# A graph-network layer on one core: the first transposes placed behind the threshold products, and last node steps with two first-layer banks and one half normalised by ScalarE

### Which function is being tuned?

```python
def _L0_gnn_ref(h, w, src, dst, W1, b1, W2, b2, U1, c1, U2, c2):
    n = h.shape[0]
    msg_in = jnp.concatenate([h[src], h[dst], w[:, None]], axis=1)
    msg = jax.nn.relu(msg_in @ W1 + b1) @ W2 + b2
    agg = jax.ops.segment_max(msg, dst, num_segments=n)
    deg = jax.ops.segment_sum(jnp.ones((dst.shape[0],), jnp.int32), dst, num_segments=n)
    agg = jnp.where((deg > 0)[:, None], agg, jnp.zeros((), h.dtype))
    upd_in = jnp.concatenate([h, agg], axis=1)
    return jax.nn.relu(upd_in @ U1 + c1) @ U2 + c2

x = _layernorm(x + _L0_gnn_ref(x, edge_weight, src, dst, ...), axis=-1)
```

### Which lines change?

On TensorE the transposes of the first edge step move from ahead of the threshold products to behind them, ahead of the last count. In the last four node steps (`LONE` on) each engine has an order of its own: the second half's first layer goes to the bank `pM`, which edge steps no longer use then; both first-layer products stand ahead of both updates; VectorE treats both residuals ahead of both normalisations; and the first half is normalised by ScalarE, as `z * rstd + offset` with `offset = -mean * rstd` from VectorE. The store waits for both engines. (Declarations of the new tile and semaphores are left out.)

```diff
@@ -242,6 +245,16 @@
         def reused(i):
             return not isinstance(i, int) or i > 0
+
+
+        LONE = STEPS - DELAY
+
+        def lone(i, u):
+            return isinstance(i, int) and R * i + u >= LONE
+
+        def hidden_bank(i, u, b):
+            return pM if b == 1 and lone(i, u) else pHn
+
         HEAD = 2
         LOOP_END = (STEPS - R) // R
         TAIL = STEPS + DELAY - R * LOOP_END
@@ -344,7 +357,11 @@
             def store(i, u):
                 step = R * i + u
-                sp.wait_ge(norm_ok, 2 * step + 2)
+                if lone(i, u):
+                    sp.wait_ge(norm_ok, 2 * LONE + step - LONE + 1)
+                    sp.wait_ge(lone_norm_ok, step - LONE + 1)
+                else:
+                    sp.wait_ge(norm_ok, 2 * step + 2)
                 if isinstance(i, int) and (step + 1) * NB > N:
                     p0, left = divmod(step * NB - (N - NB), G)
                     assert left == 0 and p0 < P
@@ -619,11 +636,14 @@
             def node_hidden(i, u, b):
                 n = 2 * (R * i + u) + b
+                bk = hidden_bank(i, u, b)
+                if isinstance(i, int) and n == 2 * LONE + 1:
+                    pe.wait_ge(agg_ok, STEPS)
                 pe.wait_ge(xnT_ok, n + 1)
-                nc.tensor.matmul(pHn[:, :], u1a[:, :], xnT[:, b, :], start=True, stop=False)
+                nc.tensor.matmul(bk[:, :], u1a[:, :], xnT[:, b, :], start=True, stop=False)
                 pe.wait_ge(lm_ok, n + 1)
                 for j in range(G):
-                    last = nc.tensor.matmul(pHn[:, :].rearrange("p (g j q) -> p j g q", j=G, q=P // G)[:, j],
+                    last = nc.tensor.matmul(bk[:, :].rearrange("p (g j q) -> p j g q", j=G, q=P // G)[:, j],
                                             agw[:, u, b * G + j, 0:D],
                                             lm[:, b * G + j, :].rearrange("p (g q) -> p g q", g=G),
                                             start=False, stop=(j == G - 1))
@@ -643,6 +663,17 @@
             def iteration(i, u):
                 node, node_next = at(i, u, -DELAY), at(i, u, 1 - DELAY)
                 edge_next, edge_past = at(i, u, 1), at(i, u, -1)
+                if real(*node) and lone(*node):
+                    transpose_nodes(*node, 1)
+                    node_hidden(*node, 0)
+                    if real(*edge_past):
+                        edge_share(*edge_past)
+                    node_hidden(*node, 1)
+                    if real(*node_next):
+                        transpose_nodes(*node_next, 0)
+                    node_updates(*node, 0)
+                    node_updates(*node, 1)
+                    return
                 if real(i, u):
                     message_hidden(i, u)
                 if real(*node):
@@ -663,11 +694,11 @@
                     node_updates(*node, 1)
             pe.wait_ge(tables_ok, 2)
-            transpose_edges(0, 0)
             for g in range(len(CUTS)):
                 cut_tiles(g)
                 if g > 0:
                     count_edges(g - 1)
+            transpose_edges(0, 0)
             count_edges(len(CUTS) - 1)
             pe.wait_ge(tables_ok, 3)
             pe.wait_ge(weights_in, 16 * NW)
@@ -728,15 +759,34 @@
             def node_relu(i, u, b):
                 act.wait_ge(n_h, 2 * (R * i + u) + b + 1)
-                nc.scalar.activation(hn[:, b, :], pHn[:, :], ACT.Relu, bias=c1c[:, :]).then_inc(hn_ok, 1)
+                nc.scalar.activation(hn[:, b, :], hidden_bank(i, u, b)[:, :], ACT.Relu, bias=c1c[:, :]).then_inc(hn_ok, 1)
             def root(i, u, b):
                 act.wait_ge(var_ok, 2 * (R * i + u) + b + 1)
                 nc.scalar.activation(std[:, b, :], mv[:, b, :, 1], ACT.Sqrt, bias=eps[:, :]).then_inc(std_ok, 1)
+            def scale_rows(i, u):
+                act.wait_ge(offset_ok, R * i + u - LONE + 1)
+                for g in range(G):
+                    z = on[:, u, g, :]
+                    last = nc.scalar.activation(z, z, ACT.Identity, bias=offset[:, g:g + 1], scale=rstd[:, 0, g:g + 1])
+                last.then_inc(lone_norm_ok, 1)
+
             def iteration(i, u):
                 node, node_next, node_past = at(i, u, -DELAY), at(i, u, 1 - DELAY), at(i, u, -DELAY - 1)
                 edge_next, edge_past = at(i, u, 1), at(i, u, -1)
+                if real(*node) and lone(*node):
+                    node_rows_T(*node, 1)
+                    node_relu(*node, 0)
+                    root(*node_past, 1)
+                    if real(*edge_past):
+                        share_rows(*edge_past)
+                    node_relu(*node, 1)
+                    if real(*node_next):
+                        node_rows_T(*node_next, 0)
+                    root(*node, 0)
+                    scale_rows(*node)
+                    return
                 if real(*at(i, u, R)):
                     gather_rows(*at(i, u, R))
                 if real(i, u):
@@ -1006,6 +1056,11 @@
                 dve.wait_ge(std_ok, n + 1)
                 nc.vector.reciprocal(rstd[:, b, :], std[:, b, :]).then_inc(rstd_ok, 1)
                 dve.wait_ge(rstd_ok, n + 1)
+                if b == 0 and lone(i, u):
+                    nc.vector.scalar_tensor_tensor(out=offset[:, :], in0=mv[:, b, :, 0], scalar=-1.0,
+                                                   in1=rstd[:, b, :], op0=ALU.mult, op1=ALU.mult
+                                                   ).then_inc(offset_ok, 1)
+                    return
                 for g in range(G):
                     last = nc.vector.tensor_scalar(z[:, g, :], z[:, g, :], mv[:, b, g, 0:1], rstd[:, b, g:g + 1],
                                                    ALU.subtract, ALU.mult)
@@ -1013,6 +1068,16 @@
             def iteration(i, u):
                 node, node_next, edge_next = at(i, u, -DELAY), at(i, u, 1 - DELAY), at(i, u, 1)
+                if real(*node) and lone(*node):
+                    if real(*node_next):
+                        match(*node_next, 0)
+                    residual(*node, 0)
+                    residual(*node, 1)
+                    if real(*node_next):
+                        match(*node_next, 1)
+                    normalise(*node, 0)
+                    normalise(*node, 1)
+                    return
                 if real(i, u):
                     running_max(i, u)
                 if isinstance(i, int) and R * i + u == 1:
```

More of the change, by code:

```diff
@@ L139, in build @@
         rstd = sb("rstd", [P, 2, G])
+        offset = sb("offset", [P, G])
         late_i = sb("late_i", [P, 1], i32)
@@ L206, in build @@
         norm_ok = sem("norm_ok")
+        offset_ok = sem("offset_ok")
+        lone_norm_ok = sem("lone_norm_ok")
         iota_ok = sem("iota_ok")
```

### What did one profiled run look like?

One profiled execution on the slowest core, in us unless ns is written; L12 is line 12 of the kernel. 1 busy time (PEld: TensorE's weight loads), 2 busy tenths in 40 slices (PEclk: granted clock), 3 DMA queues, 4 the chain that ended last, 5 costly groups with the idle time before them and its releaser, 6 DMA issues.

```text
span 1161.5 us, 27882 instructions
## 1 busy us (share of the span) xinstructions
PE 1097.6 (94%) x6730; PEld 839.7 (72%) x6730; DVE 1003.6 (86%) x3410; ACT 580.3 (50%) x1275; POOL 766.0 (66%) x795
## 2 busy tenths in 40 slices
PE   1779999999999999999999999999999999999982
PEld 1457777777777777777777777777777777777762
DVE  5548988989999989999999999998999999999884
ACT  0145555555555555555555555555555555555531
POOL 6777777777777776776776766766766767764000
PEclk9899999999999999999999999999999999999997
DMA  6259988988888888888888888888888888888661
GB/s 177 69 140 258 256 244 263 262 242 264 253 245 262 247 251 257 245 248 259 248 244 251 257 251 249 253 254 245 254 258 239 256 258 244 254 255 241 190 174 58
DMA packets 276445, 272.23 MB, mean 234 GB/s; under 512 B 35325, under 2 KB 201239, under 8 KB 276415
## 3 DMA queue, kind: packets, MB, share of 16 engines
q1 hardware_dynamic: 197469, 194.17, 58.0%
q0 software_dynamic: 25088, 51.43, 15.2%
q10 hardware_dynamic: 53858, 26.29, 8.1%
HBM read 194.28 MB, written 77.48 MB: 234 GB/s over the span
## 4 chain that ended last, share of the span: by engine, by line
PE 91%; DVE 4%; ACT 1%; DMA 1%; issue 1%; POOL 1%; SPq 0%; ACTq 0%; DVEq 0%; POOLq 0%
PE pZn L639 15%; PE pHn L626 14%; PE pHn L623 14%; PE pM L607 8%; PE pAU L616 7%; PE pXdH L601 7%; PE pXdH L603 7%; PE pXn L595 7%; PE pZn L637 4%; PE pXs L586 4%; PE pXdH L586 4%; DVE stats L995 1%; DMA xd<-in_x_dram,gi 1%; DVE on L1010 1%; DVE on L991 1%
## 5 line engine op out<-in xcount | busy, mean ns | idle before, releaser
L440 POOL DMA_INDIRECT xs<-in_x_dram,gi x392 | 387.4, 988 | 177.1 <-issue 113.9
L440 POOL DMA_INDIRECT xd<-in_x_dram,gi x392 | 374.1, 954 | 119.6 <-issue 115.6
L626 PEld LDWEIGHTS pHn<-lm,agw 128*128 128x128 f32 x1568 | 205.9, 192 | 93.7 <-issue 93.7
L1010 DVE TENSOR_SCALAR on<-on,mv,rstd 128x128 f32<-128x128 f32 x784 | 221.0, 363 | 7.1
L639 PEld LDWEIGHTS pZn<-u,hn 128*128 128x128 f32 x1568 | 206.0, 192 | 7.2
L707 ACT ACTIVATE h<-h,b1c 128x512 f32<-128x512 f32 x98 | 70.8, 722 | 278.3 <-DVE h L959 278.3
L626 PE MATMUL pHn<-lm,agw 128*128 128x128 f32 x1568 | 206.6, 275 | 0.0
L639 PE MATMUL pZn<-u,hn 128*128 128x128 f32 x1568 | 206.6, 275 | 0.0
L623 PE MATMUL pHn<-xnT,u1a 128*128 128x512 f32 x392 | 200.6, 594 | 0.0
L991 DVE TENSOR_TENSOR on<-pZn,xn 128x512 f32<-128x512 f32 x196 | 135.1, 689 | 52.6 <-PE pZn L639 41.9
L731 ACT ACTIVATE hn<-pHn,c1c 128x512 f32<-128x512 f32 x196 | 134.8, 688 | 87.0 <-PE pHn L626 83.7
(11 more groups left out here) (104 smaller groups left out, 1139.9 us busy)
## 6 DMA issues: line engine op xcount, KB each, us to landing
agw<-agu_d SPq DMA_DIRECT2D x784, 64.5 KB
xn<-in_x_dram SPq DMA_DIRECT2D x98, 512.0 KB
out_dram<-on SPq DMA_DIRECT2D x97, 512.0 KB
agu_d<-agu ACTq DMA_DIRECT2D x98, 258.0 KB
wb<-ws_d SPq DMA_DIRECT2D x98, 256.0 KB
mk<-mask_d SPq DMA_DIRECT2D x98, 128.0 KB
xs<-in_x_dram,gi POOLq DMA_INDIRECT x392
xd<-in_x_dram,gi POOLq DMA_INDIRECT x392
```

The source lines that it names most:

```text
L440: pool.indirect_dma_start(rows[:, u, j, :], None, x[:, :], bass.IndirectOffsetOnAxis(ap=gi[:, u, k, j:j + 1], axis=0)).then_inc(gathered[u ...
L626: last = nc.tensor.matmul(pHn[:, :].rearrange("p (g j q) -> p j g q", j=G, q=P // G)[:, j], agw[:, u, b * G + j, 0:D], lm[:, b * G + j, :] ...
L1010: last = nc.vector.tensor_scalar(z[:, g, :], z[:, g, :], mv[:, b, g, 0:1], rstd[:, b, g:g + 1], ALU.subtract, ALU.mult)
```

### How fast was the old version?

| | us |
|---|---|
| median of 3 runs | 1162.82 (1160.92 to 1163.43) |
| profiled execution, its own time | 1163.21 |
| its span in the trace | 1161.5 |
| TensorE (PE) busy | 1097.6 (94%) |
| VectorE (DVE) busy | 1003.6 (86%) |
| ScalarE (ACT) busy | 580.3 (50%) |
| GpSimd (POOL) busy | 766.0 (66%) |

### Faster or slower?

Change in run time: +0.69%.

The changed kernel takes 1170.25 us (median; 1169.31 to 1171.59) against 1162.41 us before, four runs of each: 1.0069 times as long, 95% interval 1.0052 to 1.0087. It is slower by about 8 us, and the time lies just above the range given. The profiled execution took 1171.59 us, with a span of 1169.8 us against 1161.5 us before.

What follows compares the result with a forecast made beforehand. TensorE was taken to bound the main loop, and a dependence loop through VectorE, ScalarE and TensorE the last four node steps. Opening about 5 us earlier, end about 5 us later, sum near zero: 1164 us, range 1158 to 1170.

Steps and rivals of the forecast that it cites:

- The loop through ScalarE: Last four node steps: ScalarE's scaling ahead of the next step's copy lengthens the dependence loop from 8.91 to about 10.4 us.
- The clock: Late steps: TensorE idles some 4 us each; mean granted clock after such idling early was 0.83; could add a few us.
- The scaling's length: Last node steps: ScalarE's four scalings, taken like VectorE's, put about 1.1 us into the loop.
- The smaller terms of the end: First late step: updates behind the second product, 1 us more; last step: gets back about 0.4 us.
- The opening: VectorE's wait for the first threshold product shrinks from 7.51 to about 0.7 us; first edge step starts about 5 us earlier.
- The rival that was named: 1159 us: scalings take half, the end loses only about 3 us, the opening keeps 6.8 us; chance of faster 0.24.

### Why was the prediction wrong?

The prediction expected about 5 us of gain in the opening and about 5 us of loss in the last steps, and so 1164 us; the kernel took 1170.25, against 1162.41 before.

**Main cause.** In the last four node steps ScalarE scales half of each step's rows in the wrong place of its program order. The scaling waits for VectorE's offset, and behind it in ScalarE's queue stands the copy that TensorE's next product needs. That adds the scaling and the products to a loop that sets the pace, and makes TensorE idle for 4.1 to 4.5 us in each of the last three steps, after which it runs at about half its clock for some 6 us. A step went from 8.91 to 13.7 us. With this scaling given back to VectorE and all else kept, the kernel took 1154.97 us; with the same scaling on ScalarE put behind that copy it took 1158.62. The moved transposes alone made the kernel faster, 1155.81 us. In the profiled executions the last steps cost 15.4 us (8.15 of half clock, 6.1 of the longer loop, 1.3 in the first of the steps), and the opening gave 7.15 us back.

**The loop through ScalarE: right.** The prediction read from the order of the instructions that the scaling closes a longer loop, of about 10.4 us. With TensorE kept at full clock by extra products, which nobody reads, in its idle time, the loop took 10.9 us. The Trainium skill's page "PSUM — Partial Sum Buffer", section "Engine vs sequencer instructions", calls ScalarE's queue strict FIFO; the trace agrees: the next relu, whose product had ended at 1109.4 us, began at 1113.36 us, behind the scaling and the copy.

**The clock: the step that failed.** The prediction saw that TensorE would idle some 4 us a step and that the clock had been low after idling in the opening, but said only that this "could add a few us" and left it out of the sum: its terms add up to about 1163 us, and the forecast of 1164 leaves 1 us for it. It was 2.5 to 2.8 us in every turn of the loop: turns of 13.8, 13.7 and 13.4 us against 11.0, 11.0 and 10.9 us with the extra products in the idle time, 8.15 us in all and the largest single term of the loss. The clock was read as a mean, 0.83 over 20 us of the opening, which hides its size: within that stretch it was 0.53 from 48.51 to 52.17 us, where TensorE's products took twice as long. The half clock lay right in the loop, since the products that run first after the wait are the ones the next residual waits for: the first-layer pair took 2.07 us where it took 1.12 with the extra products, the matching products 1.71 instead of 0.89, the transposes 0.85 instead of 0.44. With 8.15 us for it the sum would have come to 1171 us; that this is close to the measured 1170.25 is partly luck: the other terms had the end some 2 us too cheap and the opening's gain some 2 us too small, and these two misses cancel.

**The scaling's length: too low.** Four scalings were taken like VectorE's, 1.1 us; they took 1.65. Three steps of 0.54 us more are 1.6 us. The Trainium skill's page "ScalarE: Activation LUTs", section "What ACT_TABLE_LOAD costs", gives 186 ns and 0.833 ns per element for an activation, 93 ns more for each operand that is a column of its own, and 93 ns of overlap between neighbours. An estimate by that page for four of 128 elements with two such operands is 1.64 us, and the trace agrees with its 1.65.

**The smaller terms of the end.** In the first of the late steps the updates were to come 1 us later, since they stand behind the second product; they came 1.3 us later. The last step was to give back 0.4 us and gave 0.05: four scalings of 1.65 us stand ahead of the last root, and with the scaling given back to VectorE this last part is 1.0 us shorter.

**The opening: the direction right, the size too small.** About 5 us were predicted; alone it gave 6.6 us. The first edge step came 5.7 us earlier, VectorE's work on the second 7.7 us. The difference came from the clock again: in the kernel before, the second edge step's first-layer products took 2.08 and 1.80 us, after the change 1.12 and 1.02, and the mean granted clock from 40 to 60 us rose from 0.83 to 1.00. The lead then held through the loop but for 0.6 us, as forecast.

**The rival that was named,** 1159 us, wanted scalings of half the length and an opening that keeps its whole 6.8 us. The opening came close to that, 6.6 us; the scalings were longer than expected, not shorter.

### What carries over to other kernels?

Work that is moved to an idle engine takes a place in that engine's program order; before moving it, look for what stands behind it and who waits for that. Here the kernel took 11.6 us more with the same four instructions ahead of one copy than behind it. If a change makes TensorE wait for microseconds in each step, put the half clock after the wait into the sum rather than into the margin, and price it by the products of a slow stretch, not by a mean over a long one. And read which limit comes next: with the scaling behind the copy, VectorE waited 6.5 us in all for the windows, the transfers that bring each step's edge shares, and the three turns took 28.95 us, still more than the 26.74 of the kernel before.

### What was not expected of the hardware?

After waits of 4.1 to 4.5 us TensorE's products took twice as long in three steps of three, and from 1113.5 to 1119.7 us the granted clock was 0.53. Products of no use in that wait, 3.6 us of them, kept the clock at 1.0 and made the kernel 7.2 us faster: they ended before the copy that TensorE waited for, and so delayed nothing. The length of one wait does not by itself tell whether the clock falls: with the scaling given back to VectorE, a wait of 1.63 us in the last turn was followed by a granted clock of 0.58 from 1126.17 to 1130.20 us, and the kernel before kept 1.00 through waits of up to 1.64 us in its late steps.
